# Main stage of an audio tokenizer on one core: two steps per turn of TensorE, four slots for gelu's result and g, a loop over 52 steps

## The diff under test

The main stage now goes in twos: for each duo `j` TensorE expands step 2j, contracts steps 2j-2 and 2j-1, expands step 2j+1, and projects steps 2j-4 and 2j-3. `hidden` and `g_sb` get four slots where they had two; `ps_hid` and `ps_g` stay as they were. ScalarE and VectorE follow in the order shown. `proj_done` becomes one semaphore for each half of the tokens, so the copy of a half of `ps_h` can begin when that half is summed. The first four blocks (52 steps) stand unrolled and a loop over the other twelve has 52 steps in its body. At the stage's entry ScalarE waits for the stores of `y` from the front's buffer of even tiles.

```diff
+SLOTS = 4
+ROUND = 4
+ROUND_STEPS = ROUND * STEPS
+DUOS = ROUND_STEPS // 2
...
-        hidden = sb("hidden", [P, 2, NQ, PAIR])
-        g_sb = sb("g_sb", [P, 2, PARTS, PAIR], F32R)
+        hidden = sb("hidden", [P, SLOTS, NQ, PAIR])
         wfold_b = sb("wfold_b", [P, PARTS, CHUNKS - FIRST, D], F32R)
+        g_sb = sb("g_sb", [P, SLOTS, PARTS, PAIR], F32R)
...
-        proj_done = sem("proj_done")
+        proj_done = [sem(f"proj_done{s}") for s in range(SUBS)]
...
-                def project(step, u, n, b, first=False, fresh=False):
+                def project(step, i, first_block, first=False):
+                    n = i % STEPS
                     pe.wait_ge(g_low, step + 1)
...
-                    last.then_inc(proj_done, 1)
+                        last.then_inc(proj_done[s], 1)
...
-                def main_pair(pair, first=False, ahead=True):
-                    for i in range(2 * STEPS):
-                        step = 2 * STEPS * pair + i
-                        if ahead or i + 2 < 2 * STEPS:
-                            expand(step + 2, i % 2)
-                        if ahead or i + 1 < 2 * STEPS:
-                            contract(step + 1, (i + 1) % 2, first=(first and i == 0))
-                        project(step, i % 2, i % STEPS, 2 * pair + i // STEPS, first=(first and i == 0),
-                                fresh=(first and i < STEPS))
+                def main_round(r, first=False):
+                    s0, b0 = ROUND_STEPS * r, ROUND * r
+                    for j in range(DUOS):
+                        if not (first and j == 0):
+                            expand(s0 + 2 * j, 0, first=(first and j == 0))
+                        if first and j == 1:
+                            pe.wait_ge(y_copied[1], 2 * XTILES)
+                        if not first or j >= 1:
+                            contract(s0 + 2 * j - 2, 2 * j - 2, first=(first and j == 1))
+                            contract(s0 + 2 * j - 1, 2 * j - 1, first=(first and j == 1))
+                        expand(s0 + 2 * j + 1, 1)
+                        if not first or j >= 2:
+                            project(s0 + 2 * j - 4, 2 * j - 4, b0, first)
+                            project(s0 + 2 * j - 3, 2 * j - 3, b0, first)
...
-                main_pair(0, first=True)
-                with pe.Fori(1, BLOCKS // 2 - 1) as pair:
-                    main_pair(pair)
-                main_pair(BLOCKS // 2 - 1, ahead=False)
+                main_round(0, first=True)
+                with pe.Fori(1, BLOCKS // ROUND) as r:
+                    main_round(r)
+                end, i = STEPS * BLOCKS, ROUND_STEPS
+                contract(end - 2, i - 2)
+                project(end - 4, i - 4, BLOCKS - ROUND)
+                project(end - 3, i - 3, BLOCKS - ROUND)
+                contract(end - 1, i - 1)
+                project(end - 2, i - 2, BLOCKS - ROUND)
+                project(end - 1, i - 1, BLOCKS - ROUND)
...
                 def gelu(step, i, first=False):
                     if not first:
-                        act.wait_ge(g_filled, step - 1)
+                        act.wait_ge(g_filled, step - SLOTS + 1)
...
+                def main_round(r, first=False):                   # ScalarE
+                    s0, b0 = ROUND_STEPS * r, ROUND * r
+                    for j in range(DUOS):
+                        for i in range(2 * j, 2 * j + 2):
+                            if not first or i > 2:
+                                y_high_part(s0 + i, i, b0)
+                        copy_h_at(2 * j - 5, b0, first)
+                        if first and j == 0:
...
+                            for half in range(2):
+                                act.wait_ge(y_stored[0][half], 16 * (XTILES // 2))
+                            continue
+                        gelu(s0 + 2 * j, 2 * j, first=(first and j < 2))
+                        if not first or j >= 1:
+                            g_high_part(s0 + 2 * j - 2, 2 * j - 2, first=(first and j < 3))
+                        gelu(s0 + 2 * j + 1, 2 * j + 1, first=(first and j < 2))
+                        copy_h_at(2 * j - 4, b0, first)
+                        if not first or j >= 1:
+                            g_high_part(s0 + 2 * j - 1, 2 * j - 1, first=(first and j < 3))
+                        if first:
+                            for k in wfold_chunks_at(j):
                                 split_wfold(k)
...
+                def main_round(r, first=False):                   # VectorE
+                    s0, b0 = ROUND_STEPS * r, ROUND * r
+                    for j in range(DUOS):
+                        for i in range(2 * j, 2 * j + 2):
+                            if not first or i > 2:
+                                y_low_part(s0 + i, i)
+                        copy_h_at(2 * j - 5, b0, first)
+                        stats_at(2 * j - 5, b0, first)
...
+                        g_low_part(s0 + 2 * j - 2, 2 * j - 2)
+                        copy_h_at(2 * j - 4, b0, first)
+                        g_low_part(s0 + 2 * j - 1, 2 * j - 1)
+                        stats_at(2 * j - 4, b0, first)
...
```

More of the change, by code:

```diff
@@ L181, in wfold_at, with wfold_chunks_at, block_of @@
             return wfold_a[:, v, k, :] if k < FIRST else wfold_b[:, v, k - FIRST, :]
-        def wfold_steps(i):
-            return (2 * i + 4, 2 * i + 5) if i + 2 < STEPS else ()
+        def wfold_chunks_at(j):
+            return range(4 * j, min(4 * j + 4, CHUNKS)) if j else ()
+        def block_of(first_block, i):
+            return first_block + i // STEPS
         with nc.Block() as block:
@@ L390, in expand, with contract @@
                                 last.then_inc(hid_filled, 1)
-                def contract(step, u, first=False):
+                def contract(step, i, first=False):
                     pe.wait_ge(gelu_done, 2 * step + 2)
@@ L396, in contract @@
                     for q in range(NQ):
-                        last = nc.tensor.matmul(ps_g[32 * q:32 * q + 32, u, :], w2pair[:], hidden[:, u, q, :],
+                        last = nc.tensor.matmul(ps_g[32 * q:32 * q + 32, i % 2, :], w2pair[:], hidden[:, i % SLOTS, q, :],
                                                 start=True, stop=True)
                     last.then_inc(g_filled, 1)
-                def project(step, u, n, b, first=False, fresh=False):
+                def project(step, i, first_block, first=False):
+                    n = i % STEPS
                     pe.wait_ge(g_low, step + 1)
-                    if fresh:
+                    if first and i < STEPS:
                         pe.wait_ge(wfold_low, 2 * n + 2)
                     for s in range(SUBS):
-                        if n == 0 and not first:
-                            pe.wait_ge(h_copied[s], b)
+                        if n == 0 and not (first and i == 0):
+                            pe.wait_ge(h_copied[s], block_of(first_block, i))
                         for c in range(2):
@@ L410, in project @@
                                 cols = slice(c * TB + s * P, c * TB + (s + 1) * P)
-                                last = nc.tensor.matmul(ps_h[:, s, :], g_sb[:, u, a, cols], wfold_at(v, 2 * n + c),
+                                last = nc.tensor.matmul(ps_h[:, s, :], g_sb[:, i % SLOTS, a, cols],
+                                                        wfold_at(v, 2 * n + c),
                                                         start=(n == 0 and c == 0 and m == 0),
                                                         stop=(n == STEPS - 1 and c == 1 and m == len(PRODUCTS) - 1))
-                    last.then_inc(proj_done, 1)
-                def main_pair(pair, first=False, ahead=True):
-                    for i in range(2 * STEPS):
-                        step = 2 * STEPS * pair + i
-                        if ahead or i + 2 < 2 * STEPS:
-                            expand(step + 2, i % 2)
-                        if ahead or i + 1 < 2 * STEPS:
-                            contract(step + 1, (i + 1) % 2, first=(first and i == 0))
-                        project(step, i % 2, i % STEPS, 2 * pair + i // STEPS, first=(first and i == 0),
-                                fresh=(first and i < STEPS))
+                        last.then_inc(proj_done[s], 1)
[13 more added lines that the diff above has]
+                            project(s0 + 2 * j - 3, 2 * j - 3, b0, first)
                 pe.wait_ge(ident_ready, 2)
@@ L443, in _ @@
                 front_quad(QUADS_X - 1, False, fold_before=False, last=True)
-                expand(1, 1)
-                pe.wait_ge(y_copied[1], 2 * XTILES)
-                contract(0, 0, first=True)
-                main_pair(0, first=True)
-                with pe.Fori(1, BLOCKS // 2 - 1) as pair:
-                    main_pair(pair)
-                main_pair(BLOCKS // 2 - 1, ahead=False)
+                main_round(0, first=True)
[8 more added lines that the diff above has]
```

(76 more changed lines are left out.)

## The computation

```python
def tok(x, adj, w1, w2, wp):                     # x: 256 x 256 x 207, adj: 207 x 207
    b, steps, f = x.shape
    p = 16
    xg = x.reshape(b, p, steps // p, f).transpose(0, 1, 3, 2)
    h = gelu(einsum('nm,bpmd->bpnd', adj, xg) @ w1)             # w1: 16 x 64, exact gelu
    g = einsum('nm,bpnd->bpmd', adj, h) @ w2                    # w2: 64 x 16
    return g.reshape(b, p, f * 16) @ wp                         # wp: 3312 x 512
...
h = tok(x, adj, w1, w2, wp)
h = h + attention(layernorm(h), ...)
h = h + experts(layernorm(h), ...)
```

## The kernel as it stood

| what | value |
|---|---|
| time, median of 3 runs | 2291.42 us (2291.22 to 2293.52) |
| the profiled execution: its own time | 2291.94 us |
| the profiled execution: its span in the profile | 2290.3 us |
| busy over the span: TensorE, ScalarE, VectorE | 94%, 55%, 46% |
| stretch of 560 to 1000 us, wholly main stage: TensorE busy | 440.00 of 440.00 us, granted clock 1.00 |
| the same stretch: ScalarE, VectorE busy | 268.66 us, 131.14 us |
| TensorE's waits from 440 to 1420 us | none in the main stage (the two listed belong to the attention behind it) |

### One profiled run, no edit

One profiled execution on the slowest core, in us unless ns is written; L12 is line 12 of the kernel. 1 busy time (PEld: TensorE's weight loads), 2 busy tenths in 40 slices (PEclk: granted clock), 3 DMA queues, 4 the chain that ended last, 5 costly groups with the idle time before them and its releaser, 6 DMA issues. The chain is left out here.

```text
span 2290.3 us, 41135 instructions
## 1 busy us (share of the span) xinstructions
PE 2143.7 (94%) x16240; PEld 1443.3 (63%) x16240; DVE 1054.6 (46%) x1498; ACT 1249.0 (55%) x1752; POOL 278.4 (12%) x279
## 2 busy tenths in 40 slices
PE   6999999999999999999999994899897758999998
PEld 4666776555555555555555553676775427888886
DVE  6666886422322333223232233466665444555553
ACT  4666778765666666666666662322322225665664
POOL 1111110000000000000000001101000012434442
PEclk9999999999999999999999996999999878999999
DMA  8999999112221221211122103100001235767764
GB/s 328 332 334 344 335 365 346 54 54 70 70 63 56 69 69 60 69 60 47 58 69 69 57 22 143 57 19 37 18 18 37 106 124 171 188 183 185 204 179 74
DMA packets 182569, 294.30 MB, mean 128 GB/s; under 512 B 9189, under 2 KB 116312, under 8 KB 171736
## 3 DMA queue, kind: packets, MB, share of 16 engines
q1 hardware_dynamic: 155352, 189.74, 25.4%
q0 software_dynamic: 27136, 103.41, 14.1%
HBM read 189.83 MB, written 103.28 MB: 128 GB/s over the span
## 5 line engine op out<-in xcount | busy, mean ns | idle before, releaser
L525 ACT ACTIVATE hidden<-ps_hid 128x1024 f32<-128x1024 f32 x416 | 403.8, 1023 | 353.9 <-PE ps_hid L387 353.9
L690 DVE TENSOR_TENSOR g_sb<-ps_g,g_sb 128x512 fp32r<-128x512 f32 x208 | 143.9, 692 | 684.7 <-ACT g_sb L533 684.7
L411 PE MATMUL ps_h<-wfold_b,g_sb 128*128 128x512 f32 x1536 | 387.6, 401 | 0.0
L411 PEld LDWEIGHTS ps_h<-wfold_b,g_sb 128*128 128x128 f32 x1536 | 278.6, 188 | 161.9 <-issue 106.4
L339 PE MATMUL ps_y<-xs,adjT 32*128 32x512 f32 (+1 forms) x5120 | 303.2, 392 | 9.1 <-DVE xs L611 9.1
L339 PEld LDWEIGHTS ps_y<-xs,adjT 32*128 32x128 f32 (+1 forms) x5120 | 232.4, 164 | 84.6 <-issue 19.0
L411 PE MATMUL ps_h<-wfold_a,g_sb 128*128 128x512 f32 x960 | 242.5, 401 | 0.0
L411 PEld LDWEIGHTS ps_h<-wfold_a,g_sb 128*128 128x128 f32 x960 | 174.1, 188 | 102.4 <-issue 67.8
L397 PE MATMUL ps_g<-hidden,w2pair 128*32 128x512 f32 x1664 | 222.4, 607 | 1.3 <-ACT y_out L475 1.3
L387 PE MATMUL ps_hid<-y_split,w1t 32*128 32x512 f32 x2496 | 201.8, 426 | 1.2 <-ACT hidden L525 1.2
L1640 PE MATMUL ps_hid<-pickedT,w_sb 128*128 128x512 f32 x768 | 192.2, 400 | 1.6 <-DVE pickedT L1749 1.6
(11 more groups left out here) (153 smaller groups left out, 2275.4 us busy)
## 6 DMA issues: line engine op xcount, KB each, us to landing
x_in<-in_x SPq DMA_DIRECT2D x32, 1656.0 KB, 11.0
y_dram<-y_out POOLq DMA_DIRECT2D x32, 1024.0 KB, 7.0
w_in<-in_L_ffn_w SPq DMA_DIRECT2D x32, 1024.0 KB, 6.9
y_dram<-y_out POOLq DMA_DIRECT2D x32, 640.0 KB, 7.9
y_turned<-y_dram SPq DMA_DIRECT2D x32, 640.0 KB, 5.5
y_turned<-y_dram SPq DMA_DIRECT2D x64, 256.0 KB, 3.0
y_turned<-y_dram SPq DMA_DIRECT2D x32, 512.0 KB, 4.7
wp_in<-in_L_tok_wp SPq DMA_DIRECT2D x32, 256.0 KB, 3.7
```

Of the source, the lines that this page charges most:

```text
L411: last = nc.tensor.matmul(ps_h[:, s, :], g_sb[:, u, a, cols], wfold_at(v, 2 * n + c), start=(n == 0 and c == 0 and m == 0), stop=(n == STE ...
L525: nc.scalar.activation(hidden[:, i % 2, 2 * half:2 * half + 2, :], ps_hid[:, 2 * half:2 * half + 2, :], ACT.Gelu).then_inc(gelu_done, 1)
L690: nc.vector.tensor_tensor(g_sb[:, i % 2, PART_LOW, :], ps_g[:, i % 2, :], high(g_sb[:, i % 2, PART_HIGH, :]), ALU.subtract).then_inc(g_low, 1)
```

## On the chip

About level: a run takes 0.23% more time than it did.

The change made the kernel slower by a little: 2298.97 us (median of 10 runs, 2298.01 to 2300.8) beside 2293.31 us for the kernel before in the same comparison (10 runs, 2291.22 to 2296.81). The ratio is 1.0023 with a 95% interval of 1.0014 to 1.0033. The forecast was 2270 us, counted from the 2291.42 us that the kernel before took in its first three runs.

The account below looks back on a forecast made before the run. TensorE was taken to bound the main stage; 104 duos at 9.50 us in place of 9.71 save 22 us, less one or two for block ends and entry, giving 2270 us, range 2248 to 2284.

Parts of the forecast that it names:

- TensorE bounds the stage and turns between kinds of matmul cost time: Main stage: TensorE is busy throughout 560 to 1000 us; six turns between matmul kinds in two steps become four.
- The wait for gelu of the step before: Expand 2j+1 needs the single ps_hid buffer: TensorE waits 0.1 to 0.3 us, starting it about 3.0 us into the duo.
- The gain per duo, 0.21 us: Main stage: a duo takes 9.50 us in place of 9.71; 104 duos times 0.21 us is 22 us.
- One or two microseconds: Odd block ends inside a projection pair, where ps_h must be copied, and the deeper entry may cost this together.
- One time for all 104 duos: Main stage: the same 9.50 us, a gain of 0.21 us, was counted for each of the 104 duos.
- The rival named for a slower kernel: Main stage, ScalarE: y and g splits delay gelu 0.6 us per duo, 10.1 us each, about 2332 us; slower at 0.07.

## Review

### Why the prediction was wrong

The main cause of the outcome is two places where the orders given to ScalarE and VectorE hold TensorE: the entry of the main stage, where splits of the folded weights stand ahead of splits of `y`, and eight block ends, where the block's statistics do. Together the two places cost 17.5 us (12.0 and 5.5), while 104 duos (two steps each) that gain 0.15 us bring 15.6. Some 4 of the entry's 12.0 come from TensorE's own deeper order. With the splits at the entry rearranged and the block statistics taken one duo later, and nothing else changed, the kernel took 2285.8 us, 13.2 less than the change as it was made (2298.97) and 0.35% less than the kernel before (ratio 0.9965, 0.9953 to 0.9977).

- **TensorE bounds the stage and turns between kinds of matmul cost time: right.** With TensorE's order alone put back to six turns the duo in the loop took 9.74 us; with four it takes 9.56. A second contraction behind the first took 0.86 us and a second projection 2.70, where alone they had cost 0.99 and 2.96. The Trainium skill, page "TensorEngine Tiling (Array Packing)", section "Key Properties", says that changing the tiling mode drains TensorE. The traces agree in that such a turn costs time, 0.13 and 0.26 us for these two; a drain itself shows in no row.
- **The wait for gelu of the step before: right.** The second expand was forecast to wait for it until 3.0 us into the duo, and it starts at 3.00. That gives back 0.25 of the 0.4 us that the turns bring.
- **The gain per duo, 0.21 us: mis-sized.** It is 0.15 (9.56 in place of 9.71). The projection that follows another was put at 2.64 us, twelve matmuls 0.22 us apart, from three matmuls seen at a window's edge: their spacing, (0.85 - 0.40) / 2, is 0.225 us before rounding, and twelve of that are 2.70. It takes 2.70. Over 104 duos that is 6 us.
- **"One or two microseconds" for block ends and the deeper entry: this is the step that failed.** The term stood without a row, and it measured 17.5 us. The entry, from the second expand to the seventh, takes 27.99 us where the kernel before needs 18.1 for the same matmuls, 9.9 more, and the next three duos lose some 0.7 each to the same splits of the folded weights, 2.1 in all. With the entry alone rearranged, so that these splits come two duos later and `y` of steps 4 and 5 is split ahead of them, the kernel took 2291.11 us, 7.9 less. The remaining 4.2 of the 9.9 stay: the first projection now stands behind the expand of step 5 and not of step 2, and TensorE has nothing to run while it waits for gelu; this is read from the trace. The eight block ends inside a projection pair lose 0.69 us each, 5.5 in all, because VectorE takes the block's statistics ahead of the split of `y` that the next expand needs. With the statistics alone taken one duo later the kernel took 2293.94 us, 5.0 less. The prediction looked at the copy of `ps_h` there, which costs nothing: with the copy left in its place these duos went to 9.56 us in the loop. The statistics behind it were not followed.
- **One time for all 104 duos: wrong for the first round.** In the unrolled first round a duo takes 9.72 us and not 9.56. Handing over between TensorE and ScalarE takes longer there (0.06 us from expand to gelu and 0.09 from gelu to expand), and the new order has both on its path in every duo. That is some 0.16 us for 21 duos, 3.4 us.

These terms add up: 6 + 9.9 + 2.1 + 5.5 + 3.4 = 26.9 us, and the measured difference (+5.7) lies 27.5 us above the forecast one (-21.8, from 104 times 0.21). All of it arises in the main stage: its last two projections start at 1393.43 us of the trace after the change and at 1387.82 before, 5.6 later.

- **The rival named for a slower kernel: did not occur.** It had ScalarE's splits delay gelu by 0.6 us in every duo. In the loop gelu starts 1.01 us behind its expand, as in the kernel before; the delay came in eight duos through VectorE, and at the entry through the splits of both engines.

### What to carry to other kernels

A reordering that gains 0.15 us in each of 104 rounds earns 16 us, and one wait at the entry and one late instruction at block ends ate it. So follow each engine's own order through the first rounds and through the rounds with extra work, not through the steady round alone. Deepening a pipeline by two steps means that TensorE has less to run while it fills, so work that only later rounds need should stand behind what the filling needs. And an engine order fitted to one order of TensorE is not neutral to another: with TensorE's order alone put back to six turns, the kernel took 2337.95 us, 39 more than with the change.

### What the runs showed of the hardware that was not expected

TensorE's granted clock fell to its lower level right behind waits in which the transfers were no cause. After the change the rows by stretch at the entry are these (us, TensorE busy, granted clock, DMA share, GB/s):

```profile
389.60:396.80 7.20, 1.01 (x16) 0.90 0.94 367
396.80:402.00 5.20, 5.16 (x31) 0.50 0.72 215
402.00:409.30 7.30, 6.71 (x40) 0.99 0.10 31
```

Behind 6.23 us of idleness the clock stands at 0.50, which is 1.2 GHz of 2.4, for the next 5.2 us: expand and contractions take 5.15 us there (401.99 - 396.84) and 3.00 in the loop with the wait for gelu, so this wait costs about 2 us beyond itself. With the splits rearranged and the statistics taken later the wait before that expand is 2.12 us, and the mean clock is 0.63 in the 4.2 us behind it. The kernel before has one such stretch too: 0.52 from 385.5 to 388.9 us, behind waits of 1.25 and 0.86 us. The new order has two, the first at 0.63 from 385.5 to 389.6 us, behind a wait of 3.18.

Handing over through a semaphore was slower in this kernel's unrolled code than in its loop's body. gelu starts 1.07 us behind its expand in the first round and 1.01 in the loop, the next expand 0.14 us behind gelu in the first round and 0.05 in the loop; the duos change from 9.72 to 9.56 us with the first one of the loop. The kernel before shows the first of these too, in both of its unrolled parts, where nothing waited for it: 455 us (456.06 - 454.99) and 1377 us (1378.19 - 1377.12) with 1.07, and 1004 us (1004.42 - 1003.41), inside the loop, with 1.01. It therefore does not belong to the beginning of the stage. What makes it so was not tried.
